# A vision tower on 8 cores: where in a slot the turning of probabilities and the values stand

## The chip, the cores and the metric

The kernel runs on the 8 cores of one Trainium2 chip. Each core computes 4 of the 32 images with a program of its own and nothing is exchanged between cores. The metric is the device time of the slowest core in microseconds. The matrix engine is called PE below, the vector engine DVE, the scalar engine ACT, GpSimd POOL and the engine that issues the DMAs SP.

## The reference

A state-space kernel makes the 256 tokens of an image, a class token is put ahead of them, and one transformer layer follows: attention with normalised queries and keys over 16 heads of 64, and a gated feed-forward part.

```python
h = tok(log_dt, inv_A_real, A_imag, B_ri, x, 256)
h = concatenate([cls_tok, h], axis=1)
xn = ln_w * layernorm(layernorm(h)) + ln_b
q, k, v = heads(xn @ Wq), heads(xn @ Wkv)
q, k = rmsnorm(q, q_gamma, 8), rmsnorm(k, k_gamma, 8)
h = h + (softmax(q @ k.T) @ v) @ Wo
g = sum(relu(s[..., None] * W1 + b1) * W2, -1) + b2
h = h + g @ Wout + bout
```

where s is the second normalisation of h times Win plus a bias.

## The kernel before

A preamble of about 75 us makes the tokens of all 4 images and the weights' halves; it is the same in both kernels. Then `image_program` runs the layer for the 4 images, numbered 0 to 3. Numbers that need more than 16 bits are held as a high and a low part of 16 bits each, and a product is made of three matmuls (high by high, high by low, low by high).

The work of an image is laid out in 16 **slots**, one for each head. `schedule` (L811) writes one list, `ORDER` (L850), of pairs of a kind of work and a slot, and every engine walks through this same list (`images`, L1132) and issues what it has to do for each entry. Each engine runs its instructions strictly in the order of its own program, and engines meet at semaphores alone. So the list sets the order of each queue. A slot's entries are: the attention of the slot, then the slot's **jobs**: pieces of the output projection and feed-forward part of the image before ("back", table `BACK`, L789), pieces of the projection of this image and the next ("front", `NEXT_FRONT`, L754), the gates and the normalisations. A front job is some matmuls on PE into one of two banks, a copy by ACT (the high part) and a subtraction by DVE (the low part), which sets the bank free.

The attention of a slot h works on several heads at once, each some slots late (`EXP_LAG, PT_LAG, AV_LAG = 1, 3, 4`, L785). In the kernel before, all of it stands at the head of the slot:

- PE (`attention`, L1274): in even slots **S**, the scores of heads h and h+1 (`scores`, matmuls of L1241), into two of three banks; then **V**, the product of probabilities and values of head h-4 (`values`, L1270); then **T**, the turning of the probabilities of head h-3 (`transpose_probs`, L1255), into one bank of its own.
- ACT (L1467): **E**, the exponentials of head h-1 (`exponentials`, L1448), then **H**, the high part of the turned probabilities of head h-3 (`high_probs`, L1464).
- DVE (L1617): in slots 0 and 8 first four small instructions that scale the inverse norms of the queries (L1628 to L1636); **M**, scaling and maximum of the scores of head h (`max_and_bias`, two instructions of L1580 with a read each); **L**, the low part of the turned probabilities of head h-3 (`copy_probs`, L1595); and once in four slots **O**, which scales the finished values of four heads by the inverse of their sums and takes them out of the bank (`output_group`, L1613, writing to the tile called d_w_t).

What waits for what: T of a head needs its E, and L of the head before it (one bank). H needs T. L needs H. V of a head needs its L. M needs S. O needs the V of all four heads, and the V of the next group's first head needs O (one bank). The back jobs "ot0" to "ot3" turn what O left, one job for each group (`back_job`, L1389, L1404 on PE, copied by ACT in L1525):

```python
BACK = [("ot0", -3, "act"), ("ot1", -2, "act"), ("ot2", 0, "act"), ("ot3", 4, "act"),
```

A number below 0 counts back from the end of the image: ot0 and ot1 of an image run in its slots 13 and 14, ot2 and ot3 in slots 0 and 4 of the next image. The groups' O stand in slots 7, 11, 15 and, of the next image, 3. In a slot's jobs the back jobs come first.

Of the kernel before, what the change touches and what calls it, by code (L numbers as in the profile page):

```python
# [15 lines left out]
ALU = mybir.AluOpType  # L16
# [5 lines left out]
BATCHES = ALL_BATCHES // CORES  # L22
# [4 lines left out]
HEADS, DH = 16, 64  # L27
# [4 lines left out]
GROUPS = 4  # L32
# [778 lines left out]
def schedule():  # L811

    order = [("pre", 0, n) for n in PRE_SLOTS] + [("class", 0, 0)]
    for slot in range(FIRST_SLOT, FILL):
        order.append(("front", 0, slot))
    for b in range(BATCHES):
        for slot in range(HEADS):
            order.append(("attention", b, slot))
            if b == BATCHES - 1:
                order.append(("rows", b, slot - ROWS_FROM))  # L820
            if b >= 2:
                order.append(("back", b - 2, HEADS + slot))
            if b >= 1:
                order.append(("back", b - 1, slot))
            order.append(("back", b, slot - HEADS))
            if b == 0 and slot in FIRST_SLOTS:
                order += [("front", f, n) for f, n in FIRST_SLOTS[slot]]
            else:
                fronts = [("front", b, slot + FRONT_SHIFT), ("front", b + 1, slot - FRONT_SHIFT)]

                order += fronts if slot == FRONT_SHIFT - 4 else reversed(fronts)
            if b >= 2:
                order.append(("gates", b - 2, HEADS + slot))
            if b >= 1:
                order.append(("gates", b - 1, slot))
                if b + 1 < BATCHES:
                    order.append(("pre", b + 1, slot - FRONT_SHIFT))
            if b == 0 and 1 <= slot <= len(PRE_SLOTS):
                order.append(("pre", 1, PRE_SLOTS[slot - 1]))
            if b + 2 < BATCHES:  # L840
                order.append(("pre", b + 2, slot - FRONT_SHIFT - HEADS))
    for slot in range(HEADS):
        if slot < AV_LAG:
            order.append(("attention", BATCHES, slot))
        order += [("back", BATCHES - 2, HEADS + slot), ("back", BATCHES - 1, slot), ("gates", BATCHES - 1, slot),
                  ("rows", BATCHES - 1, HEADS + slot - ROWS_FROM)]
    return order
# [183 lines left out]
def image_program(nc, psum, wt, tokens, cls, out):  # L1031
# [3 lines left out]
    with ctx:  # L1035
# [93 lines left out]

        class_rows = ClassRows(nc, ctx, psum, wt, xb, pcc, out, front)  # L1130

        def images(eng, attention, front_work, back_work, pre_work=nothing, gates=nothing, rows=nothing,  # L1132
                   directions=nothing):

            work = {"attention": attention, "front": front_work, "back": back_work, "pre": pre_work, "gates": gates,
                    "rows": lambda b, slot: rows(eng, slot), "class": lambda b, slot: directions(eng)}
            for kind, image, slot in ORDER:
                work[kind](At(image), slot)
# [26 lines left out]
        def _(pool):  # L1165
# [55 lines left out]
                    pool.tensor_tensor(x[b.add][:, :, :], h1[:, :, :], wt.b_out[:, :].unsqueeze(1).to_broadcast([P, TT, DIM]),  # L1221
                                       ALU.add).then_inc(s["hb_ready"], 1)

            images(pool, nothing, front_work, back_work, pre_work, rows=class_rows.gpsimd)

        @block.tensor
        def _(pe):
# [44 lines left out]
                last.then_inc(s["av_done"], 1)  # L1272

            def attention(b, slot):  # L1274
                last = b.add == BATCHES
                if not last and slot % 2 == 0:
                    scores(b, slot)
                for work, lag in ((values, AV_LAG), (transpose_probs, PT_LAG)):
                    if slot >= lag:
                        if not last:  # L1280
                            work(b, slot - lag)
                    elif b.add > 0:
                        work(b + -1, HEADS + slot - lag)
# [105 lines left out]
            def back_job(b, name):  # L1389
# [36 lines left out]
                elif name == "y":  # L1426
# [5 lines left out]
                                  start=True, stop=True)  # L1432
                last.then_inc(s["back_ready"], 1)

            images(pe, attention,
                   lambda b, slot: [front_job(b, n) for n in in_slot(FRONTS[b.add], slot)],
                   back_work, rows=class_rows.tensor, directions=cls.tensor)

# [1 line left out]
        def _(act):  # L1440
# [26 lines left out]
            def attention(b, slot):  # L1467
                last = b.add == BATCHES
                for work, lag in ((exponentials, EXP_LAG), (high_probs, PT_LAG)):
                    if slot >= lag:  # L1470
                        if not last:
                            work(b, slot - lag)
                    elif b.add > 0:
                        work(b + -1, HEADS + slot - lag)

            def front_job(b, name):
                par, bank = b.parity, front.bank(b, name)
# [75 lines left out]
            images(act, attention, front_work, back_work, gates=gates, directions=cls.scalar)  # L1553

        @block.vector
        def _(dve):
# [60 lines left out]
            def attention(b, slot):  # L1617
                last = b.add == BATCHES
                started = b.add > 0
                if slot % 8 == 0 and not last:  # L1620

                    heads_of = slice(slot, slot + 8)
                    n, r, m = nrq[:, :, heads_of], rq[b.parity][:, :, heads_of], nru[:, :, heads_of]

                    wait(dve, s["rq_ready"], b, 2, slot // 8 + 1)
                    wait(dve, s["arg_ready"], b, GROUPS, slot // 4 - 2)
                    front.wait_copied(dve, b, "u")
                    at.did(ts(n, r, -1.0, None, ALU.mult))  # L1628
                    at.settle()
                    at.did(tt(m, n, u[b.parity][:, :, HEADS + slot:HEADS + slot + 8], ALU.mult))  # L1630
                    at.settle()


                    at.did(ts(n, n, wt.unscale[:, 0:1], float(DH), ALU.mult, ALU.mult))
                    at.settle()
                    at.did(ts(r, n, -1.0, None, ALU.mult))  # L1636
                if not last:
                    max_and_bias(b, slot)
                if slot >= PT_LAG:
                    if not last:  # L1640
                        copy_probs(b, slot - PT_LAG)
                elif started:
                    copy_probs(b + -1, HEADS + slot - PT_LAG)
                if not last:
                    class_key_argument(b, slot)

                for work, at_slot in ((group_sums, AV_LAG - 3), (group_inverses, AV_LAG - 2)):
                    if slot == at_slot and started:
                        work(b + -1, GROUPS - 1)
                    elif slot % 4 == at_slot % 4 and slot > at_slot and not last:  # L1650
                        work(b, (slot - at_slot - 4) // 4)
                if slot == AV_LAG - 1 and started:
                    output_group(b + -1, GROUPS - 1)

                    tt(pcls[:, :, :], ecls[:, :, :], rinv[:, :, :], ALU.mult).then_inc(s["pcls_ready"], 1)
                elif slot % 4 == (AV_LAG - 1) % 4 and slot > AV_LAG and not last:
                    output_group(b, (slot - AV_LAG - 3) // 4)

            def front_job(b, name):
                par, bank = b.parity, front.bank(b, name)  # L1660
# [144 lines left out]

                        tt(g[0][:, :], g[0][:, :], g[1][:, :], ALU.add).then_inc(s["gates_ready"], 1)

            images(dve, attention, front_work, back_work, pre_work, gates, class_rows.vector, cls.vector)

# [66 lines left out]
```

## Time and profile before

| | us |
|---|---|
| median of 3 runs | 396.58 (396.20 to 398.47) |
| the profiled execution | 397.75 |
| its span on the slowest core (core 3) | 396.0 |
| spans of the eight cores | 389.5 to 396.0 |
| busy on core 3: PE, DVE, ACT, POOL | 309.0, 292.8, 228.4, 130.8 |

The profile shows one execution, on its slowest core. Image 0's first scores start at 107.11 us; slot 0 of images 1, 2 and 3 starts at 165.15, 232.63 and 299.43 us by the scores. Busy times say how long an engine worked, the waits say what ended its idle time, and the timelines show single instructions with their starts. A start is the time at which an instruction was free to run, so the difference of two starts on a busy engine is what the first one costs.

### The profile page before, as it was taken

Reading aid. Unit: us, or ns where it says so; the run is one execution under the profiler, and the core shown is the slowest. Engines: PE = TensorE matmul, PEld = TensorE weight load, DVE = VectorE, ACT = ScalarE, POOL = GpSimd, SP = SyncE. Lnnn points to the kernel's source line nnn. Section 1 sums busy time; section 2 is a strip of 40 time slices with the busy share of each in tenths; the row PEclk is TensorE's granted clock in tenths of the full one; section 3 lists DMA queues with packets and bytes.
Section 4 is the critical chain, followed back from the end, with each engine's and each line's share of the span. In section 5 each row is a group of like instructions: output and inputs, shape, how many; then the busy total and the mean of one; then the engine's idle time right before and its main releaser. Section 6 shows DMA issues by size and latency. Waiting matters only on the chain.

```text
span 396.0 us, 9661 instructions; the slowest of 8 cores (389.5 to 396.0 us)
## 1 busy us (share of the span) xinstructions
PE 309.0 (78%) x3670; PEld 230.1 (58%) x3670; DVE 292.8 (74%) x940; ACT 228.4 (58%) x594; POOL 130.8 (33%) x109
## 2 busy tenths in 40 slices
PE   1797233797799689978997987889898989969842
PEld 1896233343556458666675755667676767846521
DVE  3796999134377977898777589978968997966365
ACT  3832540004267676885844589695579896486123
POOL 2699935031607225072033207203321320100010
PEclk9999998598679999999997999999999999998965
DMA  7992221210000000000000000000000000000000
GB/s 198 232 298 103 55 53 42 53 21 0 2 0 2 2 0 2 2 2 2 0 2 1 2 2 2 2 2 2 26 2 2 2 1 2 28 2 2 0 26 27
DMA packets 13205, 11.92 MB, mean 30 GB/s; under 512 B 8916, under 2 KB 11224, under 8 KB 13032
## 3 DMA queue, kind: packets, MB, share of 16 engines
q1 hardware_dynamic: 13160, 11.32, 10.7%
q8 instruction: 29, 0.48, 0.5%
q14 instruction: 16, 0.13, 0.1%
HBM read 9.21 MB, written 2.10 MB: 29 GB/s over the span
## 4 chain that ended last, share of the span: by engine, by line
PE 37%; DVE 31%; issue 11%; ACT 8%; POOL 8%; DMA 3%; SPq 1%; DVEq 0%; POOLq 0%; ACTq 0%
PE bank L1305 9%; DVE i_scaled L1580 4%; PE bank L1255 4%; PE bank L1270 3%; PE bank L1328 3%; PE bank L1319 3%; DVE i_pt L1595 3%; PE bank L1241 3%; DVE t_first L572 3%; PE bank L1376 3%; DVE bank L574 2%; DVE t_cp L581 2%; DVE i_g L1800 2%; ACT i_e L1448 2%; POOL t_series L699 2%
## 5 line engine op out<-in xcount | busy, mean ns | idle before, releaser
L1448 ACT ACTIVATE i_e<-bank,i_nb,i_rq 128x256 f32<-128x256 f32 x128 | 71.4, 570 | 3.1 <-DVE i_scaled L1580 2.9
L1580 DVE TENSOR_SCALAR_CACHE_REDUCE i_scaled<-bank,i_nrq,i_nru 128x256 f32<-128x256 f32 x128 | 64.2, 538 | 2.3 <-PE bank L1241 2.3
L1305 PE MATMUL bank<-k_w,i_xnt 128*128 128x512 f16 x192 | 51.1, 407 | 7.2 <-DVE i_xnt L1670 6.3
L1464 ACT ACTIVATE i_pt<-bank 128x512 f16<-128x512 f32 x64 | 38.7, 605 | 30.2 <-PE bank L1255 30.2
L1595 DVE TENSOR_TENSOR i_pt<-bank,i_pt 128x512 f16<-128x512 f32 x64 | 44.0, 688 | 15.7 <-ACT i_pt L1464 15.2
L1270 PE MATMUL bank<-i_v,i_pt 128*128 128x64 f16 x768 | 33.8, 195 | 21.3 <-DVE i_pt L1595 15.2
L1200 POOL TENSOR_TENSOR i_rk<-i_ss,k_half 128x16 f32<-128x16 f32 x8 | 23.2, 2904 | 80.0 <-DVE i_ss L1730 80.0
L1270 PEld LDWEIGHTS bank<-i_v,i_pt 128*128 128x128 f16 x768 | 27.7, 99 | 36.1 <-DVE i_pt L1595 28.7
L1255 PE MATMUL bank<-k_consts,i_e 128*128 128x128 f32 x256 | 41.0, 283 | 0.0
L1200 POOL TENSOR_TENSOR i_rq<-i_ss,k_half 128x16 f32<-128x16 f32 x8 | 23.3, 2916 | 39.0 <-DVE i_ss L1674 39.0
L434 PE MATMUL bank<-t_series,t_cp 64*32 64x32 f32 x1024 | 15.5, 237 | 25.7 <-DVE t_cp L581 18.4
L1305 PEld LDWEIGHTS bank<-k_w,i_xnt 128*128 128x128 f16 x192 | 18.8, 104 | 27.7 <-ACT i_ce L1512 4.9
L1170 POOL TENSOR_TENSOR i_rstd<-i_mv,k_half 128x2 f32<-128x2 f32 x8 | 5.6, 697 | 83.2 <-DVE i_mv L1710 42.3
L1376 PE MATMUL bank<-k_wo,d_w_t 128*128 128x256 f32 x128 | 30.9, 384 | 0.0
L434 PEld LDWEIGHTS bank<-t_series,t_cp 64*32 64x32 f32 x1024 | 14.5, 151 | 26.6 <-DVE t_cp L581 18.8
L1241 PE MATMUL bank<-i_kt,i_qt 64*128 64x256 f16 x384 | 27.8, 279 | 2.4 <-DVE i_kt L1692 2.0
L1255 PEld LDWEIGHTS bank<-k_consts,i_e 128*128 128x128 f32 x256 | 27.4, 143 | 0.2
L1448 ACT ACTIVATION_READ_ACCUMULATOR i_e<-bank,i_nb,i_rq 128x1 f32 x128 | 26.9, 210 | 0.0
L1319 PE MATMUL bank<-i_xnt,k_w 128*128 128x256 f16 x192 | 24.7, 283 | 1.3 <-DVE i_v L1684 1.3
L1376 PEld LDWEIGHTS bank<-k_wo,d_w_t 128*128 128x128 f32 x128 | 23.1, 190 | 3.8 <-issue 1.3
L421 PE MATMUL bank<-t_xnc,k_w 128*128 128x1 f32 x96 | 20.6, 352 | 4.5 <-DMA k_w<-wq 4.5
L421 PEld LDWEIGHTS bank<-t_xnc,k_w 128*128 128x128 f32 x96 | 20.6, 333 | 4.8 <-issue 4.8
(252 smaller groups left out, 653.1 us busy)
## 6 DMA issues: line engine op xcount, KB each, us to landing
k_w<-wkv SPq DMA_DIRECT2D x2, 1024.0 KB, 15.9
d_w_t<-wqk_t SPq DMA_DIRECT2D x1, 2048.0 KB, 25.9
k_w<-wq SPq DMA_DIRECT2D x1, 1024.0 KB, 9.2
k_wo<-wo SPq DMA_DIRECT2D x1, 1024.0 KB, 27.8
tokens<-turning SPq DMA_DIRECT2D x4, 256.0 KB, 2.3
x_all<-tokens SPq DMA_DIRECT2D x16, 64.0 KB, 4.3
out<-x_all SPq DMA_DIRECT2D x4, 256.0 KB, 2.2
t_ct<-x SPq DMA_DIRECT2D x1, 512.0 KB, 5.9
```

The lines of the kernel that those rows point to most:

```text
L421: last = mm(class_cols[:, j:j + 1], wt.w[:, c, j * P:(j + 1) * P], xnc[:, c:c + 1], start=(c == 0), stop=(c == LC - 1))
L1200: pool.tensor_tensor(dst[:, :, heads_of], ss[:, which, :, heads_of], wt.half[:, 0:TT * 8].rearrange("p (t h) -> p t h", t=TT), ALU.pow).th ...
L1241: ins = mm(score_bank(b, h + half)[:, t * SEQ:(t + 1) * SEQ], qt[par][rows, i, pair, t * P:(t + 1) * P], kt[par][rows, j, pair, :], start= ...
L1255: last = tr(bank[:, lo:lo + P], e[h % EXP_BUFS][:, t, k * P:(k + 1) * P], ident[:, :])
L1270: last = mm(psum[4][:, lo:lo + DH], pt[h % 2][:, i, k, t * P:(t + 1) * P], v[b.parity][:, j, k, h * DH:(h + 1) * DH], start=(n == 0), stop ...
L1305: last = mm(bank[:, :], xnt16[:, i, c, t * P:(t + 1) * P], wt.w16[j][:, c, col:col + 512], start=(n == 0), stop=(n == 5))
L1319: last = mm(bank[:, pr * SEQ:(pr + 1) * SEQ], wt.w16[j][:, c, col:col + P], xnt16[:, i, c, :], start=(n == 0), stop=(n == 5))
L1376: mm(dst, ot[:, c, t * P:(t + 1) * P], wt.wo[:, c, :], start=(c == 0), stop=False)
L1448: run(e[h % EXP_BUFS][:, t, :], score_bank(b, h)[:, t * SEQ:(t + 1) * SEQ], ACT.Exp, scale=rq[b.parity][:, t, h:h + 1], bias=nb[:, t, h:h ...
L1464: run(pt[h % 2][:, 0, :, :].rearrange("p k q -> p (k q)"), psum[TURN_BANK][:, :], ACT.Copy).then_inc(s["phi_ready"], 1)
L1580: ts(scaled[t][:, :], score_bank(b, h)[:, t * SEQ:(t + 1) * SEQ], nrq[:, t, h:h + 1], nru[:, t, h:h + 1], ALU.mult, ALU.min, accum_out=nb[ ...
L1595: tt(lo, psum[TURN_BANK][:, :], hi, ALU.subtract).then_inc(s["pt_copied"], 1)
```

## The change

`schedule` gets a new kind of entry, "turn", which stands behind all jobs of a slot, and each engine's attention is cut in two. The entry "attention" keeps S on PE, E on ACT, and on DVE the scaling of the norms, M, the sums and inverses, and O. The entry "turn" gets V and T on PE, H on ACT and L on DVE. POOL and SP have nothing in either.

O moves as well: from slots 7, 11, 15 and 3 to slots 8, 12, 0 and 4, in the attention entry behind M. In the tail behind the last image, where the four remaining slots have no jobs ahead of the turn, the last O stands behind the turn of slot 3. The small product for the class token (L1655) stays in slot 3 and gets a wait of its own on the inverses. The tables of jobs, `BACK` among them, stay as they are.

```diff
@@ schedule
                 order.append(("pre", b + 2, slot - FRONT_SHIFT - HEADS))
+            order.append(("turn", b, slot))
     for slot in range(HEADS):
         if slot < AV_LAG:
-            order.append(("attention", BATCHES, slot))
+            order += [("attention", BATCHES, slot), ("turn", BATCHES, slot)]
@@ PE
             def attention(b, slot):
+                if b.add < BATCHES and slot % 2 == 0:
+                    scores(b, slot)
+
+            def turn(b, slot):
                 last = b.add == BATCHES
-                if not last and slot % 2 == 0:
-                    scores(b, slot)
                 for work, lag in ((values, AV_LAG), (transpose_probs, PT_LAG)):
@@ ACT
+            attention, turn = lagged(exponentials, EXP_LAG), lagged(high_probs, PT_LAG)
@@ DVE, attention
                 if not last:
                     max_and_bias(b, slot)
-                if slot >= PT_LAG:
-                    if not last:
-                        copy_probs(b, slot - PT_LAG)
-                elif started:
-                    copy_probs(b + -1, HEADS + slot - PT_LAG)
...
                 if slot == AV_LAG - 1 and started:
+                    wait(dve, s["group_step"], b + -1, 2 * GROUPS, 2 * GROUPS)
+                    tt(pcls[:, :, :], ecls[:, :, :], rinv[:, :, :], ALU.mult).then_inc(s["pcls_ready"], 1)
+                if slot % 4 == AV_LAG % 4:
+                    if slot > AV_LAG:
+                        output_group(b, (slot - AV_LAG - 4) // 4)
+                    elif started:
+                        output_group(b + -1, GROUPS - 2 + slot // 4)
+
+            def turn(b, slot):
+                last = b.add == BATCHES
+                if slot >= PT_LAG:
+                    if not last:
+                        copy_probs(b, slot - PT_LAG)
+                elif b.add > 0:
+                    copy_probs(b + -1, HEADS + slot - PT_LAG)
+                if last and slot == AV_LAG - 1:
                     output_group(b + -1, GROUPS - 1)
-
-                    tt(pcls[:, :, :], ecls[:, :, :], rinv[:, :, :], ALU.mult).then_inc(s["pcls_ready"], 1)
-                elif slot % 4 == (AV_LAG - 1) % 4 and slot > AV_LAG and not last:
-                    output_group(b, (slot - AV_LAG - 3) // 4)
```

What this does to the queues is seen at three places. The first is PE at the start of image 2. Before, behind the last matmul of slot 15's jobs stand S (i_kt, i_qt), V (i_v, i_pt), T (i_e), then ot2 (d_w_t) and the first matmul of a front job:

```order
L1305 MATMUL bank<-k_w_0,i_xnt 128x512
L1241 MATMUL bank<-i_kt,i_qt 128x256 x12
L1270 MATMUL bank<-i_v,i_pt 128x64 x12
L1255 MATMUL bank<-k_consts,i_e 128x128 x4
L1404 MATMUL bank<-k_consts,d_w_t 128x128 x4
L1305 MATMUL bank<-k_w_0,i_xnt 128x512
```

Now:

```order
L1308 MATMUL bank<-k_w_0,i_xnt 128x512
L1271 MATMUL bank<-i_v,i_pt 128x64 x12
L1256 MATMUL bank<-k_consts,i_e 128x128 x4
L1242 MATMUL bank<-i_kt,i_qt 128x256 x12
L1407 MATMUL bank<-k_consts,d_w_t 128x128 x4
L1308 MATMUL bank<-k_w_0,i_xnt 128x512
```

V and T are those of slot 15 now, one head earlier each, and S moved behind them; ot2 follows S at once.

The second place is DVE at the same time, from M of slot 15 to M of slot 0. Before, L is the row i_pt, O the row d_w_t, and the four rows with i_nrq and i_rq are the scaling of the norms:

```order
L1580 TENSOR_SCALAR i_scaled,i_nb<-bank,i_nrq,i_nru 128x256 x2
L1595 TENSOR_TENSOR i_pt<-bank,i_pt 128x512
L1589 TENSOR_TENSOR i_earg<-i_nb,i_nru 128x2x4
L1613 TENSOR_TENSOR d_w_t<-bank,i_rinv 128x2x256
L1725 TENSOR_REDUCE i_ss<-i_sq 128x8
L1700 COPY i_xb<-bank 128x32
L1800 SCALAR_TENSOR_TENSOR i_g<-turning,k_cols,i_g 128x128
L1628 TENSOR_SCALAR i_nrq<-i_rq 128x2x8
L1630 TENSOR_TENSOR i_nru<-i_nrq,i_u 128x2x8
L1634 TENSOR_SCALAR i_nrq<-i_nrq,k_unscale 128x2x8
L1636 TENSOR_SCALAR i_rq<-i_nrq 128x2x8
L1580 TENSOR_SCALAR i_scaled,i_nb<-bank,i_nrq,i_nru 128x256 x2
```

Now, over the same stretch:

```order
L1585 TENSOR_SCALAR i_scaled,i_nb<-bank,i_nrq,i_nru 128x256 x2
L1594 TENSOR_TENSOR i_earg<-i_nb,i_nru 128x2x4
L1737 TENSOR_REDUCE i_ss<-i_sq 128x8
L1712 COPY i_xb<-bank 128x32
L1812 SCALAR_TENSOR_TENSOR i_g<-turning,k_cols,i_g 128x128
L1600 TENSOR_TENSOR i_pt<-bank,i_pt 128x512
L1633 TENSOR_SCALAR i_nrq<-i_rq 128x2x8
L1635 TENSOR_TENSOR i_nru<-i_nrq,i_u 128x2x8
L1639 TENSOR_SCALAR i_nrq<-i_nrq,k_unscale 128x2x8
L1641 TENSOR_SCALAR i_rq<-i_nrq 128x2x8
L1585 TENSOR_SCALAR i_scaled,i_nb<-bank,i_nrq,i_nru 128x256 x2
L1618 TENSOR_TENSOR d_w_t<-bank,i_rinv 128x2x256
```

L moved behind the jobs of slot 15, and O from the fourth row to the last, behind L, the scaling of the norms and M of slot 0.

The third place is PE around slot 4 of image 2, where ot3 stands. Before:

```order
L1328 MATMUL bank<-k_consts,i_qsq 128x2 x8
L1241 MATMUL bank<-i_kt,i_qt 128x256 x12
L1270 MATMUL bank<-i_v,i_pt 128x64 x12
L1255 MATMUL bank<-k_consts,i_e 128x128 x4
L1404 MATMUL bank<-k_consts,d_w_t 128x128 x4
L1343 MATMUL bank<-k_consts,i_lc 16x128 x2
L1296 MATMUL bank<-k_consts,i_xn 128x128 x4
```

Now:

```order
L1331 MATMUL bank<-k_consts,i_qsq 128x2 x8
L1271 MATMUL bank<-i_v,i_pt 128x64 x12
L1256 MATMUL bank<-k_consts,i_e 128x128 x4
L1242 MATMUL bank<-i_kt,i_qt 128x256 x12
L1407 MATMUL bank<-k_consts,d_w_t 128x128 x4
L1346 MATMUL bank<-k_consts,i_lc 16x128 x2
L1299 MATMUL bank<-k_consts,i_xn 128x128 x4
```

Here, too, ot3 follows S at once, and what stood between (V and T of slot 4) comes behind the slot's jobs.

## Rows read from the trace of the kernel before

**Rows 1.** The page, part 4: the chain that ended last, by engine.

```profile
PE 37%; DVE 31%; issue 11%; ACT 8%; POOL 8%; DMA 3%; SPq 1%; DVEq 0%; POOLq 0%; ACTq 0%
```

**Rows 2.** PE's waits, 115 to 345 us: in total, times, longest.

```profile
PE bank L1270 <- DVE i_pt L1595: 10.6, 14, 1.7
PE bank L1270 <- DVE d_w_t L1613: 5.9, 7, 1.5
```

**Rows 3.** PE's waits, 107 to 165 us (image 0), same columns.

```profile
PE bank L1270 <- DVE i_pt L1595: 3.0, 4, 1.4
```

**Rows 4.** Busy time by window: us, PE, PEld, DVE, ACT, POOL, PEclk, DMA share, GB/s.

```profile
229.45:252.00 22.55, 18.49 (x210) 14.05 (x209) 21.34 (x69) 18.81 (x52) 9.26 (x7) 1.00 0.01 2
281.20:299.43 18.23, 18.11 (x186) 13.80 (x186) 13.28 (x40) 12.87 (x35) 2.91 (x1) 1.00 0.00 1
```

**Rows 5.** PE in order of time, image 2, slots 0 and 1: start us, us.

```profile
232.63 0.83 PE L1241 MATMUL bank<-i_kt,i_qt 64*128 64x256 f16 x12
234.95 0.51 PE L1270 MATMUL bank<-i_v,i_pt 128*128 128x64 f16 x12 [1.50 <-DVE d_w_t L1613]
235.30 0.64 PE L1255 MATMUL bank<-k_consts,i_e 128*128 128x128 f32 x4
235.77 0.60 PE L1404 MATMUL bank<-k_consts,d_w_t 128*128 128x128 f32 x4
236.21 1.46 PE L1305 MATMUL bank<-k_w,i_xnt 128*128 128x512 f16 x6
...
239.59 1.48 PE L1319 MATMUL bank<-i_xnt,k_w 128*128 128x256 f16 x12 [0.46 <-DVE i_v L1684]
```

**Rows 6.** DVE in order of time, image 2, slots 15 (of image 1) and 0.

```profile
232.51 0.54 DVE L1580 TENSOR_SCALAR_CACHE_REDUCE i_scaled<-bank,i_nrq,i_nru 128x256 f32<-128x256 f32 x1
...
233.45 0.69 DVE L1595 TENSOR_TENSOR i_pt<-bank,i_pt 128x512 f16<-128x512 f32 x1
...
234.12 0.68 DVE L1613 TENSOR_TENSOR d_w_t<-bank,i_rinv 128x512 f32<-128x512 f32 x1
234.72 0.68 DVE L1725 TENSOR_REDUCE i_ss<-i_sq 128x8 f32<-128x512 f32 x1
...
235.67 0.17 DVE L1628 TENSOR_SCALAR i_nrq<-i_rq 128x16 f32<-128x16 f32 x1
...
236.46 0.54 DVE L1580 TENSOR_SCALAR_CACHE_REDUCE i_scaled<-bank,i_nrq,i_nru 128x256 f32<-128x256 f32 x1
```

**Rows 7.** PE in order of time, image 2, slots 3 to 5.

```profile
246.21 0.52 PE L1270 MATMUL bank<-i_v,i_pt 128*128 128x64 f16 x12 [1.75 <-DVE i_pt L1595]
...
250.12 0.83 PE L1241 MATMUL bank<-i_kt,i_qt 64*128 64x256 f16 x12
...
251.71 0.60 PE L1404 MATMUL bank<-k_consts,d_w_t 128*128 128x128 f32 x4
...
255.84 1.45 PE L1305 MATMUL bank<-k_w,i_xnt 128*128 128x512 f16 x6 [1.34 <-DVE i_xnt L1670]
```

**Rows 8.** DVE in order of time, image 2, slots 1 and 4.

```profile
243.18 1.45 DVE L1715 TENSOR_SCALAR i_xn<-x_all,i_mv,i_rstd 128x256 f32<-128x256 f32 x2
...
252.54 0.69 DVE L1595 TENSOR_TENSOR i_pt<-bank,i_pt 128x512 f16<-128x512 f32 x1 [0.47 <-ACT i_pt L1464]
```

**Rows 9.** PE in order of time: slot 0 of image 1.

```profile
166.38 0.51 PE L1270 MATMUL bank<-i_v,i_pt 128*128 128x64 f16 x12 [0.40 <-DVE d_w_t L1613]
```

**Rows 10.** Busy time by window, columns as in rows 4.

```profile
209.50:211.40 1.90, 0.02 (x2) 0.04 (x1) 1.83 (x4) 0.98 (x3) 1.47 (x2) 1.00 0.02 4
211.40:219.00 7.60, 7.60 (x54) 5.97 (x56) 5.17 (x15) 2.32 (x8) 0.00 (x0) 0.55 0.01 2
281.30:289.00 7.70, 7.68 (x80) 6.31 (x80) 6.21 (x17) 4.36 (x13) 0.00 (x0) 1.00 0.01 2
```

**Rows 11.** ACT in order of time, end of the last image.

```profile
356.76 0.60 ACT L1464 ACTIVATE i_pt<-bank 128x512 f16<-128x512 f32 x1
357.24 2.43 ACT L1543 ACTIVATE turning<-i_inner,k_cols 128x128 f32<-128x128 f32 x6
```

More of the change, by code:

```diff
@@ L1130, in image_program, with images @@
         class_rows = ClassRows(nc, ctx, psum, wt, xb, pcc, out, front)
-        def images(eng, attention, front_work, back_work, pre_work=nothing, gates=nothing, rows=nothing,
+        def images(eng, attention, turn, front_work, back_work, pre_work=nothing, gates=nothing, rows=nothing,
                    directions=nothing):
-            work = {"attention": attention, "front": front_work, "back": back_work, "pre": pre_work, "gates": gates,
+            work = {"attention": attention, "turn": turn, "front": front_work, "back": back_work, "pre": pre_work, "gates": gates,
                     "rows": lambda b, slot: rows(eng, slot), "class": lambda b, slot: directions(eng)}
@@ L1222, in back_work @@
                                        ALU.add).then_inc(s["hb_ready"], 1)
-            images(pool, nothing, front_work, back_work, pre_work, rows=class_rows.gpsimd)
+            images(pool, nothing, nothing, front_work, back_work, pre_work, rows=class_rows.gpsimd)
         @block.tensor
@@ L1433, in back_job @@
                 last.then_inc(s["back_ready"], 1)
-            images(pe, attention,
+            images(pe, attention, turn,
                    lambda b, slot: [front_job(b, n) for n in in_slot(FRONTS[b.add], slot)],
@@ L1465, in high_probs, with lagged, run_lagged @@
                     ACT.Copy).then_inc(s["phi_ready"], 1)
-            def attention(b, slot):
-                last = b.add == BATCHES
-                for work, lag in ((exponentials, EXP_LAG), (high_probs, PT_LAG)):
+            def lagged(work, lag):
+                def run_lagged(b, slot):
                     if slot >= lag:
-                        if not last:
+                        if b.add < BATCHES:
                             work(b, slot - lag)
@@ L1474, in attention @@
                         work(b + -1, HEADS + slot - lag)
+                return run_lagged
+            attention, turn = lagged(exponentials, EXP_LAG), lagged(high_probs, PT_LAG)
             def front_job(b, name):
@@ L1551, in front_work @@
                         front_job(b, n)
-            images(act, attention, front_work, back_work, gates=gates, directions=cls.scalar)
+            images(act, attention, turn, front_work, back_work, gates=gates, directions=cls.scalar)
         @block.vector
@@ L1638, in attention @@
                     max_and_bias(b, slot)
-                if slot >= PT_LAG:
-                    if not last:
-                        copy_probs(b, slot - PT_LAG)
-                elif started:
-                    copy_probs(b + -1, HEADS + slot - PT_LAG)
                 if not last:
@@ L1806, in gates @@
                         tt(g[0][:, :], g[0][:, :], g[1][:, :], ALU.add).then_inc(s["gates_ready"], 1)
-            images(dve, attention, front_work, back_work, pre_work, gates, class_rows.vector, cls.vector)
+            images(dve, attention, turn, front_work, back_work, pre_work, gates, class_rows.vector, cls.vector)
 def tower(nc, ins, out):
```

## The prediction

> **What bounds the kernel.** I read the chain that ended last first. It lies on PE for 37% and on DVE for 31% [rows 1]: neither engine sets the time alone, and the chain passes between them many times per image. So I went on to PE's waits, since the change moves just the work at which they stand. Between 115 and 345 us PE waits 14 times for L ahead of a V, 10.6 us in all, and 7 times for O ahead of the V of a new group, 5.9 us [rows 2]; together 16.5 us. Four waits for L, 3.0 us, are image 0's [rows 3]. That is what the change could win at most in this stretch. The third view, busy time by window, says how much of it is PE's to win. From slot 15 of image 1 to slot 4 of image 2 DVE is busy 21.34 of 22.55 us; there PE waits because DVE is full, and a wait that goes at one place comes back at another. From slot 11 to 15 PE is busy 18.11 of 18.23 us, and nothing is to be won [rows 4]. The timelines of slots 0 to 5 come last: they show what stands before ot2 and ot3.
>
> **The change part by part.** No instruction is added or removed, none changes its shape, and no DMA moves; POOL's and SP's queues stay as they are. The wait ahead of the class token's product is for DVE's own inverse of the slot before; I cost it at nothing, and if that cover were gone it would cost one small instruction, under 0.2 us, in each image.
>
> The rotation itself: between the jobs of one slot and those of the next PE had S, V, T and now has V, T, S; ACT had E, H and now H, E; DVE had M, L and now L, M. V of a head still has one slot's jobs and one S between it and its T. L stands earlier by an M, S later by a V and a T (0.82 us, from 234.95 to 235.77 [rows 5]), but M and E still have their inputs a slot's jobs ahead. In itself this loosens the loop. What is won is bounded by nothing and the 16.5 us.
>
> The new waits: O moved behind V by a whole turn, while ot2 and ot3 stayed at the head of slot 0's and slot 4's jobs. Both need the O that the same slot's attention now issues on DVE, and on PE only S stands between T and them. Behind the waiting ot2 or ot3 are queued all jobs of the slot on PE, with them the copies on ACT and DVE, then V and T. Before, O stood in the slot ahead, and V, T and that slot's jobs lay between.
>
> Slot 0 of image 2, laid out with the durations of before. The slot 15 jobs end on PE at 232.63 [rows 5]. DVE reaches the end of slot 14 at 232.51 [rows 6] and now has to do L first: 233.45 to 234.12 is 0.67, so L ends at 233.18. V waits for it, takes 0.35 (234.95 to 235.30) and T 0.64, so T ends at 234.17 [rows 5]; H takes 0.60 [rows 11] and ends at 234.77. Meanwhile DVE does M (232.51 to 233.45, 0.94) until 234.12 and slot 15's jobs (234.72 to 235.67, 0.95) until 235.07; then L 0.67, the scaling of the norms 0.79 (235.67 to 236.46), M 0.94 and O 0.68 [rows 6]: O ends at 238.15. PE has finished S at about 234.8 and stands still for 3.3 us, where it stood 1.50 before. ot2 starts at 238.15, not 235.77. The front job behind it starts 0.44 later, its matmuls take 1.46 [rows 5], its high part 0.60 and its low part 0.69 (the shapes of H and L [rows 8, 11]): the bank is free at 241.34 for the job of slot 1 that started at 239.59. Slot 0 loses 1.75.
>
> Slot 4: from the end of T, H, L, M and O take 0.60 + 0.67 + 0.94 + 0.68 = 2.9, of which S covers 0.6. PE waits 2.3 for ot3, where it waited for nothing (S at 250.12, ot3 at 251.71 [rows 7]). Some returns: the first job of slot 5 stood 1.34 for the input that DVE copies [rows 7], and ahead of that copy DVE waited 0.47 for H and did an L of 0.67 [rows 8]; both stand elsewhere now, 1.1. Slot 4 loses 1.2.
>
> From the 2.95 comes off what the loosened loop wins in the other slots. The largest wait there is 1.75 ahead of slot 3's V [rows 7], because L stood behind a normalisation of 1.45 [rows 8]; now a slot's jobs lie between. But DVE is nearly full in that stretch and PE will meet it a little later, so I credit 0.55. That leaves 2.4 an image. Image 1's slot 0 stood only 0.40 before [rows 9], so its loss by the bare chain is larger, and its DVE has fewer gates, so its gain is larger too; I take 2.4 for images 1, 2 and 3 alike, 7.2 in all. Bounds: the bare waits are 0.60 + 0.67 + 0.79 + 0.94 + 0.68 - 0.6 = 3.1 in slot 0 and 2.3 in slot 4, 5.4 an image and 16.2 in all. If every one of the 16.5 us of old waits goes, -0.3 remains; if only the 1.50 and the 0.40 go, 14.3.
>
> Image 0 has no image before it, so no ot2 or ot3: I credit 0.5 of its 3.0, between 0 and 3.0.
>
> The tail: H of head 12 stood ahead of six gate instructions of ACT that take 2.43 [rows 11]; it now stands behind them, and V, T, H and L of the last heads follow it one by one. PE was busy with the class rows for part of that time. I take +1, between 0 and 2.4.
>
> The sum is 7.2 - 0.5 + 1.0 = +7.7. The profiled execution took 397.75 (span 396.0 and 1.75 around it), so this one would take 405.45; the median of the runs is 1.2 below the profiled execution, which makes 404.3.
>
> **The rivals.** A, faster: the loosened loop wins all of the 16.5, and the new waits come out at half, 8.1, because DVE, with L ahead of M, reaches O before PE needs it. That is -8.4, about 388. For it speaks that 21 of PE's waits stand at V alone; against it that O needs a T, H, L, two small chains and M in a row, which the new order fixes.
>
> B, no difference: the bare new waits of 16.2 against the old 16.5, -0.3, about 396.3. It decides where PE, not DVE, bounds slots 1 to 10. The busy windows speak against it for slots 0 to 4 and leave it open for the rest.
>
> C, slower still, by the clock: at 209.50 PE stood still for 1.9 us, and from 211.40 on its granted clock was 0.55 for 7.6 us, mostly the lower of its two levels; after a like wait, at 281.30, it stayed at 1.00 [rows 10]. At full clock the 7.6 us would have been about 4.2, so a drop costs up to 3.4. The new waits of slot 0 are longer than either. Three such drops, of which 2 us each reach the end since DVE shares the bound, add 6: about 410.3. The Trainium skill's page "TensorE: Matmul & The Clock Gate" (section "HAM oscillation — how this bites in real kernels") says that gaps in which the matmuls stop let the clock fall and the matmuls behind the gap pay. The trace agrees once and not the second time.
>
> That the change does not do what it says is excluded by the order of the queues.
>
> **How the numbers follow.** A measurement of this kernel tells about 1%, 4 us, from no change. The forecast, +4 to +12, gets 0.50; B 0.19; A 0.14; C 0.17. Slower by over 1% (above 400.5) takes the forecast but for 0.02, and C: 0.65. Within 1% takes B and those 0.02, less 0.01 of B that reaches below: 0.20. Faster is A and that 0.01: 0.15. The range must leave out no more than 2 in 10: it reaches down to 392.5, into A's upper edge and with all of B, and up to 412, with most of C; beyond lie 0.12 below and 0.05 above. The forecast's own range is 400.5 to 409.
>
> **What would show it.** Right: PE waits of 2 to 3.5 us at the d_w_t transposes (L1407 in the new file) for O at slots 0 and 4 of images 1 to 3, six in all, where there were none; the waits ahead of V nearly gone in image 0 and smaller in the others; busy times unchanged; the starts of slot 0 of image 2 and 3 each about 2 to 3 us further apart from the one before. For the tail: L of head 12 behind the gates, and the end about 1 us later from the last scores on. For C: a granted clock near 0.5 behind a wait at ot2. Wrong: waits at ot2 below 1.5 us, or waits ahead of V that fell by more than the new ones add; or a total below 400.

## The result and the profile after

The changed kernel took 417.61 us (median of 4 runs, 417.23 to 418.84) against 396.86 for the kernel before: a ratio of 1.052, 95% interval 1.048 to 1.056, or +20.7 us. The forecast was +7.7 (404.3), its range ended at 412. The direction was right and the size was not.

The profiled execution has a span of 417.1 us on its slowest core, 6, against 396.0 on core 3 before. The chain that ended last, by engine, answers to [rows 1]:

```profile
PE 46%; DVE 27%; issue 11%; ACT 8%; DMA 4%; POOL 3%; SPq 1%; DVEq 0%; POOLq 0%; ACTq 0%
```

PE's share of the chain rose and DVE's fell. Next PE's waits from 115 to 360 us (line, what it waited for, us in total, times, longest), which answer to [rows 2]:

```profile
PE bank L1407 <- DVE d_w_t L1618: 16.9, 6, 3.6
PE bank L1420 <- DVE i_carrier L1787: 4.4, 2, 2.7
PE bank L1308 <- ACT i_ce L1517: 3.8, 2, 2.0
PE bank L1271 <- DVE d_w_t L1618: 3.3, 3, 1.5
PE bank L1271 <- DVE i_pt L1600: 3.3, 6, 0.7
```

The first row is new and is the wait that the prediction laid out: ot2 and ot3 of images 1 to 3, six times, 16.9 us where 16.2 were worked out. The waits ahead of V fell from 16.5 us to 6.6. The third row is new too, and no step had it: ce is the exponentials of the class token's scores on ACT, and L1308 is a job that makes keys or values. In image 0 (107 to 165 us), against [rows 3]:

```profile
PE bank L1271 <- DVE d_w_t L1618: 1.5, 1, 1.5
PE bank L1271 <- DVE i_pt L1600: 0.6, 1, 0.6
```

The wait for L fell from 3.0 to 0.6, the one for O went from 0.9 to 1.5. The places themselves, PE in order of time, image 2 (start, duration, line, in brackets the wait ahead), against [rows 5, 7]:

```profile
237.41 0.83 PE L1242 MATMUL bank<-i_kt,i_qt 64*128 64x256 f16 x12
241.57 0.63 PE L1407 MATMUL bank<-k_consts,d_w_t 128*128 128x128 f32 x4 [3.33 <-DVE d_w_t L1618]
242.03 1.97 PE L1308 MATMUL bank<-k_w,i_xnt 128*128 128x512 f16 x6
...
259.30 0.63 PE L1407 MATMUL bank<-k_consts,d_w_t 128*128 128x128 f32 x4 [2.27 <-DVE d_w_t L1618]
...
261.55 1.10 PE L1256 MATMUL bank<-k_consts,i_e 128*128 128x128 f32 x4
262.44 0.63 PE L1414 MATMUL bank<-k_consts,i_pcls 128*16 128x128 f32 x2
264.86 1.47 PE L1308 MATMUL bank<-k_w,i_xnt 128*128 128x512 f16 x6 [1.78 <-ACT i_ce L1517]
```

ot2 waits 3.33 where 3.3 was laid out, ot3 2.27 where 2.3 was. DVE in the same slot 0 goes through the chain of the prediction link by link, L, norms, M, O (compare [rows 6]):

```profile
238.43 0.68 DVE L1600 TENSOR_TENSOR i_pt<-bank,i_pt 128x512 f16<-128x512 f32 x1
239.03 0.16 DVE L1633 TENSOR_SCALAR i_nrq<-i_rq 128x16 f32<-128x16 f32 x1
...
239.80 0.54 DVE L1585 TENSOR_SCALAR_CACHE_REDUCE i_scaled<-bank,i_nrq,i_nru 128x256 f32<-128x256 f32 x1
...
240.74 0.69 DVE L1618 TENSOR_TENSOR d_w_t<-bank,i_rinv 128x512 f32<-128x512 f32 x1
```

What the prediction's sum lacked stands in two other places of the rows above: the front job behind ot2 (values, L1308) took 1.97 us, which took 1.46 before [rows 5], and T at 261.55 took 1.10, which took 0.64. The granted clock in these stretches was 0.64 and 0.59 (shown in the section on the prediction). The busy time by window shows how much this makes (columns as in [rows 4]). Two small jobs serve as marks: xb in slot 15 and z2t in slot 11. For each kernel the first row holds images 1 to 3, from the start of xb in image 0 to z2t in the last image, and the second goes from there to the last z2t. The kernel before, core 3:

```profile
162.84:342.43 179.59, 158.91 (x1632) 121.74 (x1630) 150.57 (x483) 130.15 (x361) 51.83 (x32) 0.98 0.01 4
342.43:380.85 38.42, 29.76 (x280) 20.37 (x277) 23.22 (x77) 17.67 (x50) 2.49 (x3) 0.94 0.02 8
```

The changed kernel, core 6:

```profile
160.92:358.40 197.48, 167.19 (x1631) 126.84 (x1631) 151.28 (x480) 129.36 (x360) 51.67 (x32) 0.94 0.01 4
358.40:401.94 43.54, 31.40 (x296) 22.20 (x293) 24.58 (x80) 18.80 (x52) 2.49 (x3) 0.90 0.02 7
```

Images 1 to 3 are 17.9 us longer. With the same matmuls (1632 and 1631) PE is busy 8.3 longer, 158.91 to 167.19, at a mean granted clock of 0.94 instead of 0.98; and it stands idle 9.6 longer, 179.59 - 158.91 = 20.7 before and 197.48 - 167.19 = 30.3 now. The last stretch is 5.1 longer. The 16 more matmuls in it are the V and T of slot 11, which now stand behind the z2t at which I cut; they take 0.92 (from V at 358.89 to S at 359.81), so 4.2 is a real loss.

The same cut on all 8 cores of the profiled execution, medians in us:

| kernel (label) | image 0 | image 1 | image 2 | image 3 to z2t | last stretch |
|---|---|---|---|---|---|
| before | 53.97 | 65.99 | 66.79 | 45.31 | 38.47 |
| changed | 52.66 | 72.86 | 72.75 | 50.38 | 42.34 |
| e1_ot_later | 52.54 | 68.89 | 69.94 | 49.68 | 43.07 |
| e2_o_closes | 51.44 | 65.30 | 70.22 | 48.31 | 42.24 |
| e4_fill | 52.98 | 71.20 | 72.07 | 49.18 | 42.20 |
| e5_ot_behind | 51.36 | 64.43 | 69.25 | 45.46 | 42.13 |
| e7_both | 51.50 | 66.58 | 67.73 | 45.47 | 40.83 |
| e9_ce_early | 52.91 | 68.95 | 69.81 | 51.95 | 42.83 |

Image 0 runs from the first S to xb of slot 15, the next two from xb to xb. In every rotated version image 0 is 0.92 shorter and the last stretch 0.92 longer by the cut alone. By these medians PE's busy time in images 1 to 3 grew from 157.4 to 165.7 us and its idle time from 20.7 to 30.3, so both parts stand on all cores and not on the slowest alone.

### The profile page after: what moved, and what is told of

Read it like the earlier page. It is cut to its first block, busy times and chain, and to the rows that moved or that the text cites. A ratio compares the mean times of both kernels' runs of the same rounds, so it can differ in the third digit from the quotient of the medians.

```text
span 417.1 us, 9661 instructions; the slowest of 8 cores (409.2 to 417.1 us)
## 1 busy us (share of the span) xinstructions
PE 316.7 (76%) x3670; PEld 235.6 (56%) x3670; DVE 294.5 (71%) x940; ACT 228.3 (55%) x594; POOL 130.8 (31%) x109
## 4 chain that ended last, share of the span: by engine, by line
PE 46%; DVE 27%; issue 11%; ACT 8%; DMA 4%; POOL 3%; SPq 1%; DVEq 0%; POOLq 0%; ACTq 0%
PE bank L1308 9%; PE bank L421 5%; PE bank L1256 5%; DVE i_scaled L1585 4%; PE bank L1271 4%; PE bank L1322 3%; PE bank L1331 3%; PE bank L1379 3%; PE bank L1242 3%; DVE t_first L572 3%; DVE bank L574 2%; DMA k_w<-wq 2%; DVE i_pt L1600 2%; DVE t_cp L581 2%; PE bank L1407 2%
## 5 line engine op out<-in xcount | busy, mean ns | idle before, releaser
L1308 PE MATMUL bank<-k_w,i_xnt 128*128 128x512 f16 x192 | 53.1, 419 | 9.1 <-DVE i_xnt L1682 4.0
L1271 PE MATMUL bank<-i_v,i_pt 128*128 128x64 f16 x768 | 34.7, 197 | 14.7 <-DVE d_w_t L1618 7.5
L1271 PEld LDWEIGHTS bank<-i_v,i_pt 128*128 128x128 f16 x768 | 30.6, 102 | 25.1 <-DVE i_pt L1600 16.2
L1256 PE MATMUL bank<-k_consts,i_e 128*128 128x128 f32 x256 | 42.8, 293 | 0.0
L1308 PEld LDWEIGHTS bank<-k_w,i_xnt 128*128 128x128 f16 x192 | 19.3, 107 | 31.1 <-ACT i_ce L1517 6.7
L1256 PEld LDWEIGHTS bank<-k_consts,i_e 128*128 128x128 f32 x256 | 28.7, 148 | 0.0
L1407 PE MATMUL bank<-k_consts,d_w_t 128*128 128x128 f32 x64 | 11.5, 310 | 16.9 <-DVE d_w_t L1618 16.9
```

What stands on the lines that cost most here:

```text
L1256: last = tr(bank[:, lo:lo + P], e[h % EXP_BUFS][:, t, k * P:(k + 1) * P], ident[:, :])
L1271: last = mm(psum[4][:, lo:lo + DH], pt[h % 2][:, i, k, t * P:(t + 1) * P], v[b.parity][:, j, k, h * DH:(h + 1) * DH], start=(n == 0), stop ...
L1308: last = mm(bank[:, :], xnt16[:, i, c, t * P:(t + 1) * P], wt.w16[j][:, c, col:col + 512], start=(n == 0), stop=(n == 5))
```

## The experiments

The theory after the first look: O's place behind M costs most of it, by the waits at ot2 and ot3, by the clock behind them and in the tail. The rivals: only the place of ot2 and ot3 costs; or the rotation itself does. Each ratio below is to runs of the kernel before made alongside, with medians of 398.8 to 400.0 us; an expectation in microseconds is to be read against 396.86, so that 411 us stands for 1.036.

**ot2 and ot3 one slot later.**

```diff
-BACK = [("ot0", -3, "act"), ("ot1", -2, "act"), ("ot2", 0, "act"), ("ot3", 4, "act"),
+BACK = [("ot0", -3, "act"), ("ot1", -2, "act"), ("ot2", 1, "act"), ("ot3", 5, "act"),
```

> The changed kernel with ot2 in slot 1 and ot3 in slot 5 instead of 0 and 4, so that a turn lies between O and them. Theory T (the loss of images 1 to 3, +18 us in the trace, is the six waits for O at ot2 and ot3, 16.9 us, with the lower clock behind them): the six waits go, about 400 (398 to 404), what stays over the kernel before being the tail's +5 less image 0's gain of 2.5. Rival R (the rotation itself is slower, because H and E stand behind the jobs on ACT, and the waits at ot2 and ot3 only took the place of others): 5 us or less come back, above 411.

Measured: 1.029 (1.027 to 1.031), between the two. PE's waits, core 5, 160 to 355 us:

```profile
PE bank L1271 <- DVE d_w_t L1618: 11.4, 8, 2.0
PE bank L1414 <- ACT d_w_t L1530: 5.5, 3, 1.8
```

The wait for O did not go; most of it moved to the next reader of what O frees, the V that opens the new group (L1271). The second row is a flaw of the edit: the class token's transposition in slot 5 now meets ACT's copy of ot3. So moving the reader recovered 2.3 of the 5.2 points, with this flaw in it.

**O back to closing the slot**, behind L of slots 3, 7, 11 and 15, everything else as changed.

```diff
-                if slot % 4 == AV_LAG % 4:
-                    if slot > AV_LAG:
-                        output_group(b, (slot - AV_LAG - 4) // 4)
...
-                if last and slot == AV_LAG - 1:
+                if slot == AV_LAG - 1 and b.add > 0:
                     output_group(b + -1, GROUPS - 1)
+                elif slot % 4 == (AV_LAG - 1) % 4 and slot > AV_LAG and not last:
+                    output_group(b, (slot - AV_LAG - 3) // 4)
```

> The changed kernel with O back one place, behind L in the turn of slots 3, 7, 11 and 15, so that the scaling of the norms and M no longer stand between L and O. T: the wait at ot2 falls by 1.7 and the one at ot3 by 0.9, three times each, 8 us, and up to 8 more if the shorter waits no longer bring the clock down: 401 to 410. R: no gain, since O now holds up M of the next slot: 415 or more.

Measured: 1.011 (1.007 to 1.015). This one move of one DVE instruction gives back 4.1 of the 5.2 points, as theory T held. In images 1 to 3 it took 7.6 us off PE's idle time (30.3 to 22.7, medians of the cores) and 4.6 off its busy time (165.7 to 161.1). PE's waits, core 5, images 1 to 3:

```profile
PE bank L1407 <- DVE d_w_t L1618: 9.0, 6, 1.9
PE bank L1271 <- DVE i_pt L1600: 4.3, 7, 1.0
PE bank L1308 <- ACT i_ce L1517: 4.0, 2, 2.0
```

ot2 and ot3 still wait, 1.34 to 1.88 each, since in the new order only S stands between T and them.

**O back, and the back jobs of slots 0 and 4 behind the front jobs** (on all engines; O as in the run above).

```diff
-            if b >= 1:
+            behind = slot in (0, 4)
+            if b >= 1 and not behind:
                 order.append(("back", b - 1, slot))
...
+            if b >= 1 and behind:
+                order.append(("back", b - 1, slot))
```

> The changed kernel with O (the group's scaling) back behind L in the turn of slots 3, 7, 11 and 15, as in the run that closed the slot with O (1.011), and with the back jobs of slots 0 and 4 behind the front jobs of the same slot. Theory 1 (what remains of the loss is ot2 and ot3 standing at the head of their slots, ahead of work that is ready): PE's waits at the d_w_t transposes for O fall from 9.0 us in 6 to under 1.5, images 1 to 3 lose about 2 us each against that run, and the ratio comes to 0.99 to 1.00. Theory 2 (DVE is full in slots 0 to 4, so where PE waits doesn't matter): the waits go over to V for L (8.8 us there, 14 or more here) and the ratio stays at 1.005 to 1.015.

Measured: 1.0026 (0.9998 to 1.0053): no difference from the kernel before that can be told, and just above what the first theory named. The waits, core 1, 115 to 345 us:

```profile
PE bank L1274 <- DVE i_pt L1603: 4.6, 9, 0.9
PE bank L1325 <- DVE i_v L1696: 4.6, 3, 1.6
PE bank L1311 <- ACT i_ce L1520: 4.0, 2, 2.0
PE bank L1410 <- DVE d_w_t L1621: 2.2, 3, 1.0
```

9.0 at ot2 and ot3 fell to 2.2, but 4.6 at the query job of slot 1 (L1325), which was 0.5 in the run before, came up in its place.

**The last image's turn ahead of the jobs** in slots 13 to 15, alone on the changed kernel, then with O back, then with all of it.

```diff
+            early = b == BATCHES - 1 and slot >= 13
+            if early:
+                order.append(("turn", b, slot))
...
-            order.append(("turn", b, slot))
+            if not early:
+                order.append(("turn", b, slot))
```

> The changed kernel with the turn of slots 13 to 15 of the last image back ahead of the jobs, and nothing else. If the tail's +5.2 us comes from H and L standing behind the gates of these slots: 412 to 414. If it only carries on a delay from further up, or comes from O's place: 416 to 418.

Measured: 1.055 (1.053 to 1.058), no gain; in the profile the last stretch even grew, from 42.34 to 45.28 us (medians), for a reason that is not settled. In the changed kernel PE's V of head 12 waits for O of the third group, and DVE has O and L behind six gate instructions:

```profile
377.75 0.80 PE L1271 MATMUL bank<-i_v,i_pt 128*128 128x64 f16 x12 [3.67 <-DVE d_w_t L1618]
```

```profile
374.07 2.01 DVE L1812 SCALAR_TENSOR_TENSOR i_g<-turning,k_cols,i_g 128x128 f32<-128x128 f32 x6
...
376.32 0.68 DVE L1600 TENSOR_TENSOR i_pt<-bank,i_pt 128x512 f16<-128x512 f32 x1
376.92 0.68 DVE L1618 TENSOR_TENSOR d_w_t<-bank,i_rinv 128x512 f32<-128x512 f32 x1
```

Turning the slots back moves L but not O, which stands in the slot behind them.

> The changed kernel with O back behind L in the turn of slots 3, 7, 11 and 15 and, in slots 13 to 15 of the last image alone, the turn ahead of the slot's jobs. Theory 1 (the last stretch is longer because H, L and O of the last heads stand behind the gates): the stretch from z2t of slot 11 to the last z2t goes from 42.2 back to 38.5 to 40 us and the ratio from 1.011 to about 1.00. Turning the last slots around without moving O gave nothing, since O of the third group still stood behind the gates in the slot after. Theory 2 (the stretch is longer for another reason, such as the class rows meeting the jobs otherwise): it stays above 41.5, ratio 1.008 to 1.015.

Measured: 1.016 (1.013 to 1.019). The last stretch of the profile went from 42.24 to 40.69 (median of the cores), part of the way that the first theory named. The time does not show it: the interval overlaps that of 1.011. The two theories are not told apart by it.

> Both of the edits before together: O closes the slot, ot2 and ot3 behind the front jobs of slots 0 and 4, and the turn ahead of the jobs in slots 13 to 15 of the last image. If the rotation itself loosens the loop, as the prediction held, and the three places account for the loss, this one is below the kernel before: ratio 0.975 to 0.99, with image 0's gain of 1.3 us kept and images 1 to 3 at or below those of before (66.0, 66.8, 45.3). If the rotation wins nothing outside image 0, 0.995 to 1.005. If the parts don't add up because DVE bounds, above 1.005.

Measured: 1.0016 (0.998 to 1.005), the middle case: with O back, ot2 and ot3 moved back and the last turns early, the rotation wins nothing that can be measured. This is not the rotation by itself, since the version keeps waits of its own, the same as those shown for the run with the back jobs behind the front jobs: 4.6 us at the query job (1.3 before) and 4.0 for ce (none before). In the profile's slowest core, images 1 to 3 and, inside them, slot 15 of image 1 to slot 4 of image 2:

```profile
159.06:341.10 182.04, 162.50 (x1630) 123.38 (x1630) 151.26 (x480) 128.79 (x360) 51.85 (x32) 0.96 0.01 4
```

```profile
227.10:250.00 22.90, 19.30 (x213) 14.20 (x210) 21.72 (x69) 19.18 (x52) 10.21 (x7) 1.00 0.01 2
```

PE's idle time in images 1 to 3 is 19.5 us, against 20.7 before. In the shorter stretch DVE is busy 21.72 of 22.90 us, as it was 21.34 of 22.55 [rows 4].

**O alone moved, without the rotation**, on the kernel before.

```diff
                     max_and_bias(b, slot)
+                if slot % 4 == AV_LAG % 4:
+                    if slot > AV_LAG:
+                        output_group(b, (slot - AV_LAG - 4) // 4)
+                    elif started:
+                        output_group(b + -1, GROUPS - 2 + slot // 4)
...
-                    output_group(b + -1, GROUPS - 1)
-
+                    if last:
+                        output_group(b + -1, GROUPS - 1)
+                    wait(dve, s["group_step"], b + -1, 2 * GROUPS, 2 * GROUPS)
                     tt(pcls[:, :, :], ecls[:, :, :], rinv[:, :, :], ALU.mult).then_inc(s["pcls_ready"], 1)
-                elif slot % 4 == (AV_LAG - 1) % 4 and slot > AV_LAG and not last:
-                    output_group(b, (slot - AV_LAG - 3) // 4)
```

> The kernel before, without the rotation, with O alone moved from ahead of the class token's product in slots 3, 7, 11 and 15 to behind M of the slot after (the last one of the last image stays). Theory 1 (O's place is the larger part of the change's cost, rotation or not): the V that opens a new group, and behind it ot2 and ot3, wait for O; V for O grows from 4.7 us in 5 to 10 us or more in 11, and the ratio is 1.02 to 1.04. Theory 2 (only O together with the rotation costs, because in the old order the turn and a slot's jobs still lie between O and ot2): ot2 and ot3 wait for nothing, and the ratio is 0.99 to 1.01.

Measured: 1.171 (1.163 to 1.179), the first theory's direction and far beyond its size. Core 4, images 1 to 3, the window and PE's first wait:

```profile
177.98:405.00 227.02, 184.20 (x1621) 140.28 (x1620) 151.73 (x480) 129.94 (x359) 51.76 (x32) 0.84 0.01 2
```

```profile
PE bank L1270 <- DVE d_w_t L1613: 30.9, 11, 4.2
```

In the old order V follows S at once, so with O behind M the V of each new group stands through M and O: 2.8 us a time. PE's idle time is 42.8 (20.7 before) and its busy time 184.2 (158.9), at a clock of 0.84 (0.98 before): in images 1 to 3 more than half of the loss, 25.3 of 47.4 us, is added busy time for the same matmuls.

**The clock by itself**: unused matmuls in the time in which PE waits at ot2 (14) and ot3 (10).

```diff
+                    if b.add < BATCHES - 1 and j >= 2:
+                        for _ in range(14 if j == 2 else 10):
+                            mm(bank[:, :], ident16[:, :], wt.w16[0][:, 0, 0:512], start=True, stop=True)
                     wait(pe, s["o_copied"], b, GROUPS, j + 1)
```

> The changed kernel with 14 and 10 matmuls without use (128x512, into the bank that ot2 and ot3 then write anew) ahead of the waits of ot2 and ot3, so that PE is busy while it waits. If the lower clock behind the waits costs time of its own (PE's busy time rose by 8 us in the three stretches from slot 0 to slot 5): 409 to 413, with a granted clock of 1.00 there. If the clock costs nothing because DVE and ACT set the pace: 416 to 419.

Measured: 1.036 (1.034 to 1.039). Filling the waits, which shortens none of what they wait for, gives back 1.6 points, 6.4 us; that is within what was expected for the clock having a price. Behind ot2 of image 2, core 6, the granted clock is 1.00, where the changed kernel had 0.64:

```profile
242.60:247.30 4.70, 4.37 (x41) 3.33 (x42) 2.74 (x7) 3.20 (x8) 3.56 (x2) 1.00 0.00 0
```

In the one profiled execution images 1 to 3 are 3.5 us shorter (the medians of the table), so the price in time lies between 3.5 and 6.4 by this run.

**The class scores' exponentials (ce) one slot earlier**, on the changed kernel and on the version with O and the back jobs put right.

```diff
-LC_MAX_SLOT, LC_EXP_SLOT, LC_SUM_SLOT = -4, -3, -2
+LC_MAX_SLOT, LC_EXP_SLOT, LC_SUM_SLOT = -4, -4, -2
```

ACT in the changed kernel, ahead of the key job at 264.86:

```profile
262.69 0.60 ACT L1467 ACTIVATE i_pt<-bank 128x512 f16<-128x512 f32 x1 [1.74 <-PE bank L1256]
263.18 0.56 ACT L1451 ACTIVATE i_e<-bank,i_nb,i_rq 128x256 f32<-128x256 f32 x1
...
264.26 0.45 ACT L1517 ACTIVATE i_ce<-bank,i_ncm 16x256 f32<-16x256 f32 x1
```

ce empties the bank that the key job of slot 5 needs, and H and E stand ahead of it.

> The changed kernel with the exponentials of the class scores (ce on ACT) one slot earlier, in slot 4's ce place of the slot before the one they had. Theory 1 (the 1.1 us an image that the prediction gave back at slot 5 did not come, because the first key job of slot 5 now waits for ce, which stands on ACT behind H and E): that wait of 3.8 us in 2 disappears, images 2 and 3 lose 1 to 2 us each, ratio 1.043 to 1.048. Theory 2 (the wait only covers another, of the DVE's copy or of the next V for L): the waits come up again within the slot and the ratio stays at 1.049 to 1.056.

Measured: 1.036 (1.031 to 1.040), a larger gain than either theory had. The same place, PE, core 5:

```profile
259.48 0.63 PE L1407 MATMUL bank<-k_consts,d_w_t 128*128 128x128 f32 x4 [2.27 <-DVE d_w_t L1618]
...
263.06 1.45 PE L1308 MATMUL bank<-k_w,i_xnt 128*128 128x512 f16 x6 [1.27 <-DVE i_xnt L1682]
```

The wait for ce is gone, but a wait of 1.27 for the copied input stands in its place, as the second theory held (1.34 before the change, [rows 7]). From ot3 to the key job it is 3.58 us, where the changed kernel took 5.56. Core 3 of the changed kernel, at the same place with the granted clock at 1.00, took 4.31:

```profile
257.61 0.63 PE L1407 MATMUL bank<-k_consts,d_w_t 128*128 128x128 f32 x4 [2.27 <-DVE d_w_t L1618]
...
261.92 1.71 PE L1308 MATMUL bank<-k_w,i_xnt 128*128 128x512 f16 x6 [1.99 <-ACT i_ce L1517]
```

So of the 2.0 us won at this place 0.7 is the wait and 1.3 the clock. At large it is more one-sided: over images 1 to 3 (medians of the cores) PE's idle time fell from 30.3 to 29.7 us only and its busy time from 165.7 to 161.0. The gain is nearly all clock, with the waits at ot2 and ot3 as they were (17.0 us in 6, core 5); whether the clock fell less because the wait for ce was gone or by chance is not shown.

> The version in which O closes the slot and ot2 and ot3 stand behind the front jobs (1.0026), with the ce exponentials one slot earlier. Theory 1 (ce's wait of 4.0 us in 2 is on the path): 0.99 to 0.996, below the kernel before. Theory 2 (DVE bounds slots 0 to 5 and PE's waits only move): 0.998 to 1.006, the ce waits replaced by waits for L ahead of V.

Measured: 1.0018 (0.999 to 1.005): nothing, as the second theory held, though the wait came up elsewhere than it said. Core 2, 115 to 345 us:

```profile
PE bank L1274 <- DVE i_pt L1603: 4.6, 9, 0.9
PE bank L1325 <- DVE i_v L1696: 4.6, 3, 1.6
PE bank L1417 <- ACT d_w_t L1533: 3.8, 3, 1.3
```

The 4.0 for ce became 3.8 at the class token's transposition, for ACT's copy of ot3. No version here beats the kernel before.

## Why the prediction was right and where it failed

**The new waits: right.** Six waits at ot2 and ot3, 16.9 us for 16.2, the one of slot 0 in image 2 3.33 for 3.3, those of slot 4 2.27 for 2.3, and the chain in front of them (L, norms, M, O) as laid out. That O's place makes them is shown: putting O back alone gives 4.1 of the 5.2 points.

**Net 2.4 an image from waits: 3.2 came.** PE's idle time in images 1 to 3 grew by 9.6, where 7.2 were forecast. The step that failed is what comes back. Of the old waits ahead of V 7.6 us went in images 1 to 3 (12.2 to 4.6; the 16.5 of [rows 2] begin in image 0, whose waits the sum then credited a second time, so that the most these images could win was 12.2 and the lower bound +4.0, not -0.3). But at slot 5 3.8 in two waits for ce took the place of 1.34 each for the copied input, where I had counted 1.1 an image given back. I had looked for the input copy at slot 5 alone, and not at the bank of that key job: its ce stands on ACT behind H and E, which the change moved. With ce out of the way the copy still kept PE 1.27 there, so the 1.1 was not to be had either way. The L and the wait for H that I took off did leave that place, but the copy stands on DVE behind an instruction that needs lc (L1346), and on PE lc stands behind the waiting ot3. DVE in the changed kernel, slot 4 of image 2:

```profile
260.29 0.41 DVE L1751 TENSOR_REDUCE i_cm<-bank 16x1 f32<-16x256 f32 x1 [1.14 <-PE bank L1346]
...
261.14 0.69 DVE L1676 COPY i_xnt<-bank 128x512 f32<-128x512 f32 x1 [0.20 <-PE bank L1299]
```

So the late O made the copy late as well. The credit of 0.55 for the loosened loop was not seen either: the version with all three places changed comes to 1.0016. What the rotation is worth without that version's own waits stays open. In the stretch from slot 15 to slot 4 DVE is busy 21.72 of 22.90 there, which would explain it; that DVE's load is the cause is argued and not tried.

Two signs that the prediction named failed with this and with the clock: PE's busy time did not stay unchanged, and images 1 and 2 (from xb to xb) became 6.9 and 6.0 us longer, where 2 to 3 were named.

**The clock: left out of the sum, and the largest miss.** The step that failed here is the sum at full clock: the lower clock stood as rival C, with 6 us and a chance of 0.17, and should have been a term. These three windows lie behind ot2 of image 1, ot2 and ot3 of image 2 (columns as in [rows 10]):

```profile
168.00:171.40 3.40, 3.31 (x11) 1.83 (x12) 0.77 (x2) 0.60 (x1) 2.52 (x1) 0.53 0.00 0
241.50:246.20 4.70, 4.63 (x31) 3.54 (x32) 1.81 (x4) 2.41 (x5) 3.69 (x2) 0.64 0.02 3
259.30:262.80 3.50, 3.50 (x28) 3.10 (x28) 2.21 (x5) 1.09 (x3) 0.32 (x1) 0.59 0.00 0
```

The granted clock lies at 0.53 to 0.64 behind waits of 3.22, 3.33 and 2.27 us, mostly the lower of its two levels, 1.2 of 2.4 GHz. The term was put at nothing in the sum and measured 8.3 us of PE's busy time on the slowest cores (8.2 by the medians), of which filling the waits gave back 6.4 in time. The two sides of [rows 10] were one drop in two waits, and I priced three drops; over all 8 cores, counting a wait when ot2 or ot3 or one of the next five groups of matmuls took over 10% longer than at full clock, 29 of the 48 waits were followed by one. Length alone does not settle which: 12 of the 24 waits of 2.27 us and 17 of the 24 of 3.2 to 3.6, so the size of this term on the slowest core is partly luck. The Trainium skill's "TensorE: Matmul & The Clock Gate" (section "HAM oscillation — how this bites in real kernels") says that gaps in which the matmuls stop let the clock fall and that the matmuls behind them run at the lower clock; the trace agrees here after 29 of the 48 waits and not after the other 19.

**Image 0: right.** It is 1.3 shorter by the medians of the cores, 0.92 of it by the cut, so 0.4 was won, for 0.5 credited.

**The tail: the step mis-sized, and its place wrong.** I put +1, between 0 and 2.4, on H of head 12 behind ACT's six gates. It costs 4.2 on the slowest core and 3.0 by the medians (42.34 - 38.47 - 0.92). The wait that shows there is DVE's: O and L behind DVE's six gates (2.01 us), 3.67 at one V. I had followed L past ACT's gates and not O past DVE's. How much of the tail each of them makes is open, since turning the last slots back, with O back as well, moved the profile by 1.5 us and no measured time.

Added up on the slowest cores, 3 before and 6 after: image 0 -2.4 (core 3 took 55.7 where the median before is 53.97), images 1 to 3 +9.6 idle and +8.3 clock, last stretch +5.1, the rest +0.5: 21.1, the difference of the spans. The forecast had -0.5, +7.2, 0, +1.0. The rivals A and B are out: of the old waits 7.6 us went in images 1 to 3, but 16.9 of new ones came whole and not at half, and the time is 5.2% longer.

## What to carry to other kernels

When a producer moves later in a pipelined loop, list each reader of what it writes or frees, with the work that lies between; here the two readers that head a slot made all of the slot wait, 16.9 us in six waits, and moving them passed 11.4 us of wait to the next reader. Put the clock into the sum and not beside it where a change adds waits of PE: here it added 8.3 us of busy time beside 9.6 of idle time. Count a returned wait as a gain only after naming what is late next at that place, on every engine and for the bank as well as for the input.

## What was not expected

O behind M costs 4.1 points with the rotation (1.052 against 1.011) and 17.1 without it (1.171): the rotation takes away three quarters of the price of the place that came with it, and wins nothing that can be measured once O is moved back. And the clock behind ot2 and ot3 fell after 29 of 48 waits of 2.3 to 3.6 us in the changed kernel, and after 6 of 48 of 1.3 to 1.9 us where O closes the slot.
